# The second attention in pairs of chunks, with six sets of exponentials, and another shape of warming products

### What is the reference?

```python
scores = jnp.einsum('bhsd,bhtd->bhst', q, k) / scale
scores = jnp.clip(scores, -50.0, 50.0)
...
scores = jnp.where(attend, scores, -10000.0)
scores = jnp.clip(scores, -50.0, 50.0)
probs = jax.nn.softmax(scores, axis=-1)
...
ctx = jnp.einsum('bhst,bhtd->bhsd', probs, v)
```

### What was edited?

Scores and values are issued in pairs of chunks: scores c + 3 and c + 4, then values c and c + 1. The exponentials get six sets in place of four; the two new ones lie over the context's low parts, so ScalarE waits for the last projections of keys and values before it writes them. The copies of the last block of keys on ScalarE and VectorE stand behind chunk 1 in place of chunk 0. The ten warming products of 128 columns at the start become twenty of 64 (TP is 64).

```diff
--- before.py
+++ after.py
@@ -62,7 +62,8 @@
 PSETS = 3
 TSETS = 3
 T_BANKS = (4, 5, 3)
-ESETS = 4
+ESETS = 6
+ESETS_OF_WO = 3
 VW = D1 + 1
 NR, NSH, TOPK = 32, 2, 6
 NE = NR + NSH
@@ -74,7 +75,7 @@
 NT = -(-HE // P)
 TAIL = HE - (NT - 1) * P
 TG = 4
-WARM = 10
+WARM = 20
 BESIDE = (3, 4, 5, 6)
 KEEP = 3
 O1_PARTS = (slice(0, 1), slice(1, 2), slice(2, 4))
@@ -169,6 +170,8 @@
         wl_lo = at("w1kv_lo", 2 * (W0 + CW), [KC, 2 * H], F32R)
         wl_hi = at("w1kv_hi", 2 * (W0 + CW) + WL, [KC, 2 * H], F32R)
 
+        p_over_ctx = [at(f"p1_{n}", 2 * W0 + (n - ESETS_OF_WO - 1) * 2 * KC * QR, [2, KC * QR])[:, :, :] for n in range(ESETS_OF_WO + 1, ESETS)]
+
         w1_words = [2 * KC * (min(HE, (b + 1) * BW) - b * BW) for b in range(NB)]
         EARLY = 2 * W0 // (2 * KC * BW)
         BEHIND_GATES = EARLY
@@ -193,7 +196,7 @@
         wo = at("wo", 0, [2, 2, HPG, H])
         qb_hi = at("q1_blocks_hi", 0, [KC, HR, S], F32R)
         qb_lo = at("q1_blocks_lo", KC * QR, [KC, HR, S], F32R)
-        p = [at(f"p1_{n}", (n + 1) * 2 * KC * QR, [2, KC * QR])[:, :, :] for n in range(ESETS - 1)]
+        p = [at(f"p1_{n}", (n + 1) * 2 * KC * QR, [2, KC * QR])[:, :, :] for n in range(ESETS_OF_WO)]
         w2t = at("e_w2_tail", 4 * KC * QH, [2, H])
 
         at = area("area_q", 3 * FW // 2)
@@ -228,6 +231,7 @@
         at = area("area_pT", 2 * 2 * QG)
         pT = [at(f"probsT_{n}", 2 * n * QG, [2, QG])[:CH] for n in range(TSETS - 1)]
         p.append(at("p1_last", 0, [2, KC * QR])[:, :, :])
+        p += p_over_ctx
         at = area("area_oT", NH * TP)
         ksq = at("k_sq", 0, [2, NKV * HD])
         oT = at("oT", 0, [NH, TP])
@@ -663,9 +667,12 @@
             values1_out(5)
             act.wait_ge(m_ready, 2)
             for c in range(NC):
-                if c == 1:
+                if c == 2:
                     keys1_high(5)
                 act.wait_ge(s1_done, c + 1)
+                if c == ESETS_OF_WO + 1:
+                    act.wait_ge(k1_done, 2 * NSB)
+                    act.wait_ge(v1_done, PAIRS)
                 if c >= ESETS:
                     act.wait_ge(pv1_done, c - ESETS + 1)
                 b = 2 * (c % PSETS)
@@ -773,7 +780,7 @@
 
 
             pe.wait_ge(ones_set, 1)
-            keep_clock(WARM, 7, ones[:, :])
+            keep_clock(WARM, 7, ones[:, 0:TP])
             for kv in range(2):
                 for kc in range(KC):
                     for m, (t, w) in enumerate(THREE(chi, clo, whi, wlo)):
@@ -1036,10 +1043,12 @@
             scores1(1)
             keys1(5, 1, 2)
             scores1(2)
-            for c in range(NC):
-                if c < NC - PSETS:
-                    scores1(c + PSETS)
+            for c in range(0, NC, 2):
+                for ahead in (c + PSETS, c + PSETS + 1):
+                    if ahead < NC:
+                        scores1(ahead)
                 values1_product(c)
+                values1_product(c + 1)
             pe.wait_ge(k1_lo_ready, 2 * NSB)
             pe.wait_ge(bv1_ready, 1)
             delta([ones[:1, :TP]], lambda c, cols: bo[:1, cols], True, False)
```

### What does the profiler show before the change?

The page is one execution under the profiler, slowest core; times in us unless marked ns, Lnnn a source line. Parts: engine busy times, 40 slices in busy tenths (PEclk is TensorE's granted clock), DMA queues, the critical chain, the costliest instruction groups (busy, mean ns, idle before and its releaser), DMA issues.

```text
span 177.0 us, 3925 instructions; the slowest of 8 cores (176.7 to 177.0 us)
## 1 busy us (share of the span) xinstructions
PE 172.5 (97%) x1600; PEld 137.4 (78%) x1600; DVE 119.5 (68%) x337; ACT 91.9 (52%) x145; POOL 39.9 (23%) x45
## 2 busy tenths in 40 slices
PE   7999999999999999999999999999999999999994
PEld 7788876487877798998999987888788864337993
DVE  0486887789999996849863176865788467796000
ACT  3473565378984699590972425643698700102220
POOL 0007987738850090000400020001000002000000
PEclk9999999999999999999999999999999999999999
DMA  5999999600000593989828999939200079600000
GB/s 158 210 293 329 337 340 223 173 5 2 4 0 0 143 287 99 238 223 311 263 56 228 259 283 306 273 116 220 49 4 4 7 220 265 194 0 0 4 0 17
DMA packets 14387, 27.19 MB, mean 154 GB/s; under 512 B 767, under 2 KB 11441, under 8 KB 13346
## 3 DMA queue, kind: packets, MB, share of 16 engines
q1 hardware_dynamic: 13866, 26.59, 52.8%
q10 hardware_dynamic: 504, 0.35, 1.0%
HBM read 26.88 MB, written 0.06 MB: 152 GB/s over the span
## 4 chain that ended last, share of the span: by engine, by line
PE 91%; DVE 4%; ACT 2%; issue 2%
PE psum L720 15%; PE psum L823 11%; PE psum L1108 6%; PE psum L834 6%; PE psum L1082 6%; PE psum L770 6%; PE psum L1006 6%; PE psum L902 5%; PE psum L916 5%; PE psum L702 5%; PE psum L784 3%; PE psum L732 3%; PE psum L1020 3%; PE psum L853 2%; PE psum L743 2%
## 5 line engine op out<-in xcount | busy, mean ns | idle before, releaser
L474 POOL TENSOR_TENSOR k_r<-k_var,minus_half 125x4 f32<-125x4 f32 x12 | 14.1, 1174 | 19.2 <-DVE k_var L1209 19.1
L720 PE MATMUL psum<-w_hi,ctx_hi 128*125 128x512 f32 x40 | 16.7, 418 | 0.0
L770 PE MATMUL psum<-kT_hi_lo,qT_hi 128*112 128x500 f32 x48 | 16.5, 401 | 0.2
L1253 DVE CUSTOM_DVE_ANT_0 probs<-psum,mask 112x500 f32<-112x500 f32 x24 | 15.7, 674 | 0.4 <-issue 0.4
L720 PE MATMUL psum<-w_hi,ctx_lo 128*125 128x512 f32 x40 | 15.8, 395 | 0.0
L720 PE MATMUL psum<-w_lo,ctx_hi 128*125 128x512 f32 x40 | 15.8, 394 | 0.0
L823 PE MATMUL psum<-probsT,v 125*128 125x224 f32 x64 | 14.3, 357 | 0.0
L559 ACT ACTIVATE k_sq<-k_tok 125x512 f32<-125x512 f32 x12 | 7.6, 633 | 12.2 <-DVE k_tok L1190 12.1
L591 ACT ACTIVATE probs<-probs,s_neg_max 112x1500 f32<-112x1500 f32 x8 | 12.3, 1546 | 2.3 <-DVE s_neg_max L1258 2.3
L489 POOL TENSOR_SCALAR f_w_raw<-f_w_raw,w_scale 128x2048 f32<-128x2048 f32 x3 | 6.7, 2234 | 30.3 <-DVE w_scale L1183 30.3
L597 ACT COPY probsT<-psum 125x448 f32<-125x448 f32 x13 | 6.6, 533 | 13.2 <-PE psum L834 13.2
(11 more groups left out here) (250 smaller groups left out, 402.8 us busy)
## 6 DMA issues: line engine op xcount, KB each, us to landing
e_w<-in_e_w SPq DMA_DIRECT2D x5, 1024.0 KB, 9.2
e_w<-in_e_w SPq DMA_DIRECT2D x6, 768.0 KB, 13.0
wq<-in_L_Wq SPq DMA_DIRECT2D x1, 2048.0 KB, 15.2
wo<-in_L_Wo SPq DMA_DIRECT2D x4, 512.0 KB, 7.4
e_b<-in_e_b SPq DMA_DIRECT2D x2, 748.0 KB, 8.0
e_w<-in_e_w SPq DMA_DIRECT2D x2, 640.0 KB, 12.3
ctx_raw<-in_ctxT SPq DMA_DIRECT2D x5, 250.0 KB, 8.6
w_raw<-in_w_kv SPq DMA_DIRECT2D x4, 256.0 KB, 5.9
```

The lines of the kernel that those rows point to most:

```text
L474: pool.tensor_tensor(r, kvar[:, c % SLOTS, :], mhalf[:CH, 0:NKV], ALU.pow).then_inc(kr_ready, 1)
L720: mm = pe.matmul(ps[2 * kv + c % 2][:CH, :], t[:, c // PC, kc, c % PC * CH:(c % PC + 1) * CH], w[:, kc, kv * NKV * HD:(kv + 1) * NKV * HD] ...
L770: mm = pe.matmul(ps[m % 3][:TT, 0:SB], qq[:, 2 * u:2 * u + 2, :].rearrange("p h s -> p (h s)"), kT[:, u // 2, part, n * SB:(n + 1) * SB], ...
L1253: dve.tensor_tensor_reduce(out=probs[:TT, u % 4, n * SB:(n + 1) * SB], in0=ps[m % 3][:TT, 0:SB], in1=mask[:TT, n * SB:(n + 1) * SB], scale ...
```

### What were the times without the change?

| | us |
|---|---|
| median of three timed runs | 179.82 (179.48 to 180.08) |
| the profiled execution | 178.84 |
| its span, first to last instruction, slowest core | 177.0 |
| TensorE busy | 172.5 |
| VectorE busy | 119.5 |
| ScalarE busy | 91.9 |

### What did the forecast say?

TensorE was taken to set the pace of the second attention. Four pairs save 1.1 us and the warming products count zero: 179.8 - 1.1 = 178.7 us, range 177.9 to 179.8; faster 0.76, within 0.3% 0.18, slower 0.06.

### Faster or slower?

Slower: a run takes 4.1% more time than it did.

| | before | changed |
|---|---|---|
| median of five runs, us | 179.48 (179.31 to 180.08) | 186.97 (186.62 to 187.25) |
| ratio, 95% interval | | 1.0409 (1.0387 to 1.0431) |
| profiled execution, us | 178.84 | 186.86 |
| spans of the eight cores, us | 176.7 to 177.0 | 180.9 to 184.9 |
| TensorE busy, slowest core, us | 172.5 | 180.5 |

What follows compares the result with a forecast made beforehand.

Steps and rivals of the forecast that it cites:

- a few tenths more or less: Start of the kernel: twenty warming products of 64 columns stream as many columns as ten of 128 (4.64 us); change counted zero.
- TensorE later idles 0.76 us for an input anyway: Start of the kernel, at 8.48 us: this wait for an input would absorb a slightly longer or shorter warming.
- the prediction's strongest way to slower: Start: weight loads bind, twenty products take 9.3 us, real products start 4.6 us late, 2 regained; 181.3 us; slower 0.06.
- a milder form: Start of the kernel: a later rise of the clock would eat half the gain; no chance of its own given.
- the pairs: Second attention: a pair of chunks takes 2.45 us instead of 2.73; four pairs before the last scores save 1.1 us.
- ScalarE keeps up: Second attention: two exponentials need 2.2 us of a pair's 2.45, so ScalarE still fits.
- that the tail behind the last scores does not change: End of second attention: exponential in two parts, clipping and last values stay as before; late expert loads move forward with them.
- The sets of exponentials: Second attention: six sets keep ScalarE from waiting for two value products in a row; no size of its own given.

### Why was the prediction wrong?

**The main cause: the warming products.** Changed alone, ten products of 128 columns into twenty of 64, they took the kernel from 179.34 to 187.92 us, ratio 1.0477 (1.0460 to 1.0494). The pairs of chunks alone gave 178.91 us, ratio 0.9979 (0.9964 to 0.9993). Both together measured 186.97 against 179.48. The prediction had counted the warming products at zero.

**Failed step: the warming products stream the same number of columns, so their time changes by "a few tenths more or less".** Columns did not set their time. In the kernel before, from 1.05 us to the first real product at 5.34 on the slowest core, ten of 128 columns take 4.29 us, 0.214 for each of 20 records. With ten of 64 columns (and the pairs) the next product also starts at 5.34. In the changed kernel, with twenty of 64, it starts at 9.61, 0.214 for each of 40 records. At the 1.2 GHz of the start, then, a record takes as long with 64 columns as with 128, and ten products more cost 4.27 us. At 2.4 GHz it is alike: eight records of 56 columns with a load of 128 (line 985 of the kernel before) and warming records of 128 columns with that load both start 0.112 us apart. No run changed the size of the load; but eight records of 32 columns with a load of 64 take 0.03 us each in the kernel before, so it is no fixed price of a record, which leaves the load. The Trainium skill, "TensorE: Matmul & The Clock Gate", section "LDWEIGHTS (loading the stationary operand)", gives a load of P columns as P / 1.2 in ns, 107 for 128; an estimate of two such loads a record would be 213 ns. The trace's pace at 1.2 GHz, 214 ns, fits this; at 2.4 GHz the same load leaves 112 ns a record, where two such loads would not fit, and the measurement decides.

**Failed step: "TensorE later idles 0.76 us for an input anyway".** It did not. The row read was one of the weight loads, at 8.48 us with an idle time of 0.76 before it, put down to ScalarE's copy of the weights. In that time the product of the bias row was running on TensorE, from 7.44 to the next product's start at 8.49, and the copy had ended by 8.02:

```profile
7.41 0.61 ACT L511 CAST w_hi<-w_raw 128x512 fp32r<-128x512 f32 x1
```

With twenty products of 128 columns, first real products at 6.98 to 8.11 us were each followed by chunk 2's projections 7.55 to 7.57 us later: no part of a later start was made good. Only the one core that started as early as 5.02 us in the kernel before had waits to give back, about 0.35 us (7.91 to chunk 2). For the same reason the prediction's strongest way to slower, which had the right mechanism (9.3 us of warming for the 8.79 measured) and regained 2 us in waits, came out at 181.3 us and not near 187; it also counted no products at half pace.

**What was missing: the clock.** Of the 9.20 us that the slowest core lost at the start, more than half is not the delay. In the changed kernel the first real products run at 512 columns in 0.43 us, 1.2 GHz, until 21.0 us on the slowest core and until about 12 on the fastest, where before the slowest core ran them at 2.4 GHz from 6.19. From the first real product to chunk 2's projections this costs 4.93 us on the slowest core (12.80 against 7.87) and 1.2 to 1.3 us on the four cores that rise first (8.75 to 8.89 against 7.55 to 7.57 on the same cores before). What TensorE did before tells the cases apart. Twenty products of 64 columns ran back to back for 8.6 us without a rise. Ten of 64 were followed by products at half pace until about 8 us on one core and 16.9 on another, though their start was not late. Ten of 128 brought the rise by 6.2 us on every core of the kernel before (by 7.4 in later runs of kernels with pairs), on some cores within them. Twenty of 128 brought it within them on every core, and what followed was at full pace. That the shape of the warming products decides is shown; by what measure, and why the cores differ, stays open. The prediction named a later rise only as a milder form that "would eat half the gain". The granted clock stood at 1.00 in the first 10 us before and after, and TensorE was busy 8.95 and 8.94 us of them; the Trainium skill, "Perfetto Trace Analysis", section "Identifying the Most-Contended Engine", says that TensorE's busy share is no good measure of how close a kernel is to the limit, and points to the weight loads' share beside another measure. The trace agrees on the first: the busy time did not move while the real work began 4.27 us later. The loads' time did move, from 7.46 to 8.94 us, but it is higher in the slower kernel, as the added loads do no useful work.

The Trainium skill, "TensorE: Matmul & The Clock Gate", section "Part 1: The HAM clock gate (the "warmup" mystery)", speaks of the warm-up as a budget of time and not a number of products. By time alone the longer run would have risen first. Here 8.6 us of products of 64 columns brought no rise on any core, while with twenty of 128 columns the clock rose on every core before the first real product at 6.98 to 8.11 us; the measurement decides.

**Why the slowest core counts twice.** Before, all cores came within 0.3 us of each other. In the changed kernel the clock rises at different times, the spans are 180.9 to 184.9 us, and the time is the slowest one's. That core's 7.9 us are +4.27 (late start), +4.93 (half pace), -1.26 (pairs) and 0.12 or less in each other stretch.

**Right in mechanism and nearly in size: the pairs.** The pairs do what was said of them. Two chunks take 2.41 us in a pair for 2.73 in turns, predicted 2.45; from the attention's first scores to the first transposition of its sums it is 15.91 us for 17.17, a gain of 1.26 where 1.1 had been predicted. ScalarE keeps up, with 0.19 us of idle time before two exponentials.

**Failed step, smaller: that the tail behind the last scores does not change.** With the pairs alone the kernel gained 0.43 us (179.34 to 178.91), not 1.26. In seven of eight cores TensorE stands still for 0.3 to 1.1 us within the last four value products, with nothing in the profile that it waits for; the stretch is then up to 16.75 us, and the slowest core sets the time. On that core, besides, an input came later, and chunk 2's projections began 0.33 us later than on the slowest core before. In the kernel before, the stretch is 17.17 us on all eight cores. In the changed kernel it was short (the stretch at most 16.15), so that the pairs were worth more beside the late start: the warming products alone took 187.92 us (179.34 before), both changes 186.97 (179.48 before). The traces point to TensorE's instructions arriving late. In all six profiles of kernels with pairs the standstill comes at one and the same place of TensorE's instructions, before the 327th record of value products behind ten warming products and the 307th behind twenty, and that record starts 1.25 to 1.58 us after a packet of 16 KB on the DMA queue "instruction" has landed. No run changed their arrival, so this cause is read from traces and not shown by an experiment.

**The sets of exponentials.** The prediction gave six sets a part in keeping ScalarE from waiting. With the pairs and four sets in place of six the ratio was 0.9979 (0.9957 to 1.0001) beside 0.9986 (0.9955 to 1.0017), and the best stretch was 15.91 us with either: no part can be measured.

### What carries over to other kernels?

Cost a product by the larger of its columns and its weight load, and read the pace of the smaller form from a start-to-start spacing before calling two forms equal. Products that are there to raise the clock are judged by when the real products behind them reach full pace, not by their own length or by TensorE's busy share. An idle time before a row of weight loads is TensorE's idle time only if no product runs across it, and in a kernel on eight cores a gain counts only as far as the slowest core has it. Where an engine stands still with no releaser at the same instruction on every core, look at the packets that load its instructions.

### What did the runs show of the hardware?

- Ten and twenty warming products of 64 columns, with a load of 128 columns each, ran at 0.214 us a record, the pace of 128 columns, and left TensorE at 1.2 GHz. The 512-column products after them rose to 2.4 GHz at a different time on each core of one execution: between about 8 and 17 us behind ten, between about 12 and 21 us behind twenty.
- With a load of 128 columns a record takes 0.214 us at 1.2 GHz and 0.112 us at 2.4 GHz, with 128 moving columns as with 64 (1.2 GHz) or 56 (2.4 GHz).
- All this time the granted clock in the profile stood at 1.00: it shows the other, smaller reductions (0.81 in 20 to 30 us on core 0 of the first chip, pairs alone), not the half level at the start.
- The last value products, four runs of 32 records at 0.40 us a run, met an idle time of 0.2 to 1.2 us with no releaser on 37 of 48 cores (six profiles of kernels with pairs), always at the same place of TensorE's instructions. The record there started 1.25 to 1.58 us after a 16 KB packet of the queue "instruction" had landed.
